# Block sums of ternary tiles during attention: from 16 matmuls a tile pair to GpSimd adds and two matmuls

### Which function is being tuned?

```python
# attention: x is LayerNormed, then
q, kv = (x @ W_q.T), (x @ W_kv.T)            # 16 heads of 128
qf, kvf = l2_normalize(fft(q)), cumsum(l2_normalize(fft(kv)), axis=seq)
x = x + layernorm(ifft(qf * kvf).real @ W_o.T)
# FFN, on layernorm(x):
def ternary(w):                               # groups of 64 along a row
    scale = clip(mean(abs(wg)), 1e-8)
    return clip(round(wg / scale), -1, 1) * scale
h = relu(x @ ternary(W_fc).T) ** 2
x = x + layernorm(rms_norm(h) @ ternary(W_proj).T)
```

### What was edited?

For the first 52 tiles (56 slots of attention less 4) GpSimd waits for the absolute values and adds halves: 1024, 512, 256 and 128 columns, each add waiting for the one before, in float32. It copies the 128 sums to bf16 (hi) and subtracts that from the sum into a second bf16 tile (lo). Two tiles' hi lie side by side, and so do their lo; TensorE then makes the sum over partitions by two accumulated matmuls of 128x256. The other 76 tiles keep the 16 matmuls. On GpSimd's queue the adds for a tile stand in the slot after its Abs, ahead of the store and the load of that slot.

```diff
+NSUM = NA - 4
...
+        ks = f32(138, 1024)
+        khl = [bf(203 + 0.5 * i, 256) for i in range(2)]
...
             def tern_pair(i):
...
-                pe.wait_ge(s_abs, 2 * p + 2)
+                pe.wait_ge(*((s_klo, 2 * p + 2) if 2 * p < NSUM else (s_abs, 2 * p + 2)))
...
+                if 2 * p < NSUM:
+                    for j in range(2):
+                        h = pe.matmul(bk(TERN_BANK)[:, 0:256], c_b4, khl[j], start=(j == 0), stop=(j == 1))
+                    h.then_inc(s_tsum, 1)
+                    return
...
+            def tern_ksum(t):
+
+                if not 0 <= t < NSUM:
+                    return
+                gp.wait_ge(s_abs, t + 1)
+                if t:
+                    gp.wait_ge(s_klo, t)
+                for lv, n in enumerate((1024, 512, 256, P)):
+                    a, b = (tab(t)[:, 0:n], tab(t)[:, n:2 * n]) if lv == 0 else (ks[:, 0:n], ks[:, n:2 * n])
+                    if lv:
+                        gp.wait_ge(s_ksum, 4 * t + lv)
+                    gp.tensor_tensor(ks[:, 0:n], a, b, op=ALU.add).then_inc(s_ksum, 1)
+                hi, lo = (x[:, t % 2 * P:(t % 2 + 1) * P] for x in khl)
+                gp.wait_ge(s_ksum, 4 * t + 4)
+                if t >= 2 and t % 2 == 0:
+                    gp.wait_ge(s_tsum, t // 2)
+                gp.tensor_copy(hi, ks[:, 0:P]).then_inc(s_khi, 1)
+                gp.wait_ge(s_khi, t + 1)
+                gp.tensor_tensor(lo, ks[:, 0:P], hi, op=ALU.subtract).then_inc(s_klo, 1)
...
                 for t in tern_ahead(i):
                     tern_load(t)
+                tern_ksum(i - 1)
                 t = i - 4
...
                 if qq == 29:
                     sp.wait_ge(s_qvst[0], 15 * NDMA)
+                    sp.wait_ge(s_klo, NSUM)
                     qv_load(0)
```

More of the change, by code:

```diff
@@ L184, in build_nc @@
         s_abs, s_sgn, s_tsum, s_tsop = sem("tern_abs"), sem("tern_sign"), sem("tern_sums"), sem("tern_scale")
+        s_ksum, s_khi, s_klo = sem("tern_ksum"), sem("tern_ksum_hi"), sem("tern_ksum_lo")
         s_tmk, s_tss, s_tpr = sem("tern_mask"), sem("tern_signscale"), sem("tern_product")
```

### What did one profiled run look like?

The page is one execution under the profiler, slowest core; times in us unless marked ns, Lnnn a source line. Parts: engine busy times, 40 slices in busy tenths (PEclk is TensorE's granted clock), DMA queues, the critical chain, the costliest instruction groups (busy, mean ns, idle before and its releaser), DMA issues.

```text
span 2903.3 us, 39204 instructions; the slowest of 8 cores (2886.2 to 2903.3 us)
## 1 busy us (share of the span) xinstructions
PE 2705.7 (93%) x13600; PEld 1294.1 (45%) x13600; DVE 1380.0 (48%) x1920; ACT 1113.5 (38%) x1329; POOL 198.2 (7%) x376
## 2 busy tenths in 40 slices
PE   3589999998998879999999999999999999999995
PEld 2245455553454444444444444444444444444442
DVE  4548788887576768885501213511213421113331
ACT  4557777776476778880001210001210001220001
POOL 0001111111000011210000000000000000000000
PEclk9899999999999999999999999999999999999998
DMA  7447888889588799995545675445754444754443
GB/s 192 100 75 146 160 161 162 162 169 193 159 236 240 214 225 225 222 244 190 179 155 174 215 239 185 151 153 161 231 181 153 153 152 147 230 167 153 153 152 102
DMA packets 175469, 512.42 MB, mean 176 GB/s; under 512 B 11312, under 2 KB 27696, under 8 KB 165552
## 3 DMA queue, kind: packets, MB, share of 16 engines
q0 software_dynamic: 53568, 192.96, 30.7%
q1 hardware_dynamic: 114800, 266.62, 28.8%
q10 hardware_dynamic: 6912, 50.33, 5.7%
HBM read 486.80 MB, written 115.34 MB: 207 GB/s over the span
## 4 chain that ended last, share of the span: by engine, by line
PE 83%; DVE 5%; ACT 4%; DMA 4%; issue 3%; ACTq 0%; DVEq 0%; POOL 0%; SPq 0%; POOLq 0%
PE pall L531 30%; PE pall L514 25%; PE pall L391 14%; PE pall L461 7%; PE pall L342 2%; DVE arena L558 1%; DMA arena<-xn 1%; DVE arena L561 1%; ACT arena L798 1%; PE pall L379 1%; ACT arena L804 1%; DMA arena<-qvs 1%; DMA arena<-wo 1%; ACT arena L824 1%; PE pall L356 1%
## 5 line engine op out<-in xcount | busy, mean ns | idle before, releaser
L514 PE MATMUL pall<-arena 128*128 128x512 bf16 x4096 | 895.5, 379 | 16.3 <-DVE arena L561 16.1
L531 PE MATMUL pall<-arena 128*128 128x512 bf16 x4096 | 885.3, 379 | 1.4 <-DVE arena L754 1.4
L514 PEld LDWEIGHTS pall<-arena 128*128 128x128 bf16 x4096 | 397.7, 98 | 505.0 <-issue 35.7
L531 PEld LDWEIGHTS pall<-arena 128*128 128x128 bf16 x4096 | 400.4, 98 | 484.0 <-issue 1.9
L391 PE MATMUL pall<-arena 128*128 128x512 bf16 x2048 | 499.5, 386 | 50.6 <-ACT arena L839 22.4
L754 DVE TENSOR_TENSOR arena<-arena 128x512 bf16<-128x512 bf16 x256 | 108.4, 424 | 568.5 <-ACT arena L1005 568.5
L1019 ACT CAST arena<-pall 128x512 bf16<-128x512 f32 x64 | 37.5, 586 | 851.9 <-DVE small L774 851.9
L1005 ACT ACTIVATE arena<-pall 128x512 bf16<-128x512 f32 x256 | 152.0, 594 | 527.7 <-PE pall L514 527.4
L391 PEld LDWEIGHTS pall<-arena 128*128 128x128 bf16 x2048 | 196.7, 99 | 265.2 <-issue 64.4
L798 ACT ACTIVATE arena<-arena 128x2048 bf16<-128x2048 bf16 x128 | 245.4, 1917 | 32.8 <-DMA arena<-w1t 14.4
L804 ACT ACTIVATE arena<-arena 128x2048 bf16<-128x2048 bf16 x128 | 245.3, 1917 | 16.2 <-issue 11.0
(11 more groups left out here) (68 smaller groups left out, 1517.2 us busy)
## 6 DMA issues: line engine op xcount, KB each, us to landing
arena<-w2s SPq DMA_DIRECT2D x128, 1024.0 KB, 5.1
arena<-w1s SPq DMA_DIRECT2D x98, 1024.0 KB, 5.2
arena<-xn ACTq DMA_DIRECT2D x32, 1024.0 KB, 9.2
arena<-w2t POOLq DMA_DIRECT2D x64, 512.0 KB, 8.6
w2s<-arena POOLq DMA_DIRECT2D x64, 512.0 KB, 4.1
arena<-w1t POOLq DMA_DIRECT2D x64, 512.0 KB, 17.4
w1s<-arena POOLq DMA_DIRECT2D x64, 512.0 KB, 18.3
x2s<-arena ACTq DMA_DIRECT2D x16, 1024.0 KB, 6.1
```

What stands on the lines that cost most here:

```text
L514: h = pe.matmul(b, w[:, o:o + P], x3[:, :, k, :], start=(k == 0), stop=(k == NK - 1))
L531: h = pe.matmul(b, h2[:, o:o + P], w[:, :, k8, :], start=(k == 0), stop=(k == NM - 1))
```

### How long did it take before?

| | |
|---|---|
| time, median of 3 | 2905.57 us (2895.37 to 2908.01) |
| profiled execution | 2904.79 us, span 2903.3 us on core 3 |
| granted TensorE clock, by core | 0.979 to 0.983 |
| PE busy | 2705.7 us, 93% |
| VectorE (DVE) busy | 1380.0 us, 48% |
| ScalarE (ACT) busy | 1113.5 us, 38% |
| GpSimd (POOL) busy | 198.2 us, 7%, 376 instructions |

### Did it help?

The kernel now needs 3.2% more time.

The changed kernel takes 2996.84 us (median of 4 runs, 2995.49 to 2998.81) against 2903.3 us for the kernel before (median of 4 as well): ratio 1.0321, 95% interval 1.0289 to 1.0353, so 3.2% or about 94 us slower. The profiled execution took 2996.06 us, its span is 2994.5 us on core 0, and the granted TensorE clock of the cores lies between 0.968 and 0.971.

What follows compares the result with a forecast made beforehand. TensorE bounded attention before; GpSimd and VectorE taking turns at SBUF would then lengthen slots by 1.8 us, 94 us in all, outweighing 43 us of saved matmuls (2862 us if nothing else moved). Forecast 3000 us, range 2863 to 3065.

Steps and rivals of the forecast that it cites:

- TensorE set the pace in attention: In the attention stage TensorE is the limiting engine, busy 96.2 of 100 us, with VectorE at 82.1.
- The bounds of GpSimd's time: GpSimd's adds for one attention tile, 2048 elements, take 2.8 to 5.5 us, one to two times VectorE's 1.35 ns an element.
- The sum by turns: In an attention slot, GpSimd's reads and VectorE's 5.9 us of two-SBUF-input work alternate: 8.7 to 11.4 us against 9.2.
- the handovers: Switches between ten or so GpSimd and VectorE instructions a slot add time; with them 1.8 us a slot, 94 us, expected.
- The matmuls' gain of 43 us: In attention, dropping 14 of 16 sum matmuls from each of 26 pairs, 0.119 us each, saves TensorE 43 us.
- The other side: GpSimd's adds slip into VectorE's gaps, TensorE keeps its pace, nearly all 43 us return: 2865 us; faster overall got 0.24.

### Why was the prediction right?

The prediction was 3000 us in a range of 2863 to 3065, and 2996.84 us was measured; slower was forecast with a chance of 0.68.

The main cause: GpSimd's adds and VectorE's instructions with two SBUF inputs take turns at SBUF, and the two together no longer fit into a slot of attention. The changed kernel is 94 us slower; with the adds reading a scratch tile and nobody waiting for their sums it is still 3.19% slower (3004.45 us). With memsets at the place of the adds, which only write and take 5.5 us a tile, as long as the adds undisturbed, it is 0.69% faster than the kernel before (2883.92 us in the profiled execution). In the changed kernel's trace VectorE's three ternary instructions average 2.03, 1.82 and 1.41 us instead of 1.22, and VectorE is busy 388 of 400 us. VectorE's multiplications with one input in PSUM and one in SBUF kept their length in the same slots (678 against 686 ns). That it is the reading of an add that blocks, and not the adding, is inferred from memsets, which block nothing, and from GpSimd's plain copy, which waits for VectorE as the adds do.

The Trainium skill (SBUF — State Buffer, "Who interferes with whom") states this contention between an instruction of VectorE with two SBUF inputs and one of GpSimd that reads, and says that one which only writes is spared. This case's traces agree: VectorE's compare averages 2.03 us beside adds and 1.22 us beside memsets.

Point by point:

- That TensorE set the pace in attention, with VectorE not far behind: right, and VectorE took over. VectorE went from 82.1 to 97.2 us busy in 100, TensorE from 96.2 to 79.1.
- The bounds of GpSimd's time, 2.8 to 5.5 us a tile from a VectorE add of 512 columns in 0.692 us: the upper bound was it. Undisturbed, the four adds, the copy and the subtraction take 5.5 us (4.74 + 0.29 + 0.43), and 7.7 us on average beside VectorE (2.43 + 1.65 + 1.19 + 0.89 + 0.70 + 0.80 = 7.66). An add of 1024 columns that VectorE did not hold up took 2.17 us, 2.1 ns a column. The Trainium skill (GPSIMD Engine Reference, 3.1 Elementwise) gives 4497 ns for an add of 2048 columns of float32, by estimate 2.2 ns each; this trace, whose wide add reads bf16, is near it.
- The sum by turns, 5.9 us of VectorE and up to 5.5 us of GpSimd against a slot of 9.2 us, from which 1.8 us a slot was forecast: right in kind, and lucky in its closeness. Slots grew from 9.1 to 11.0 us, 1.9 us each, over 52 tiles 99 us; 94 us were measured at the end. But the sum allowed anything from 0.5 us less to 2.2 us more a slot, 1.8 was picked between, and the handovers that were to come on top didn't show: in full turns 5.9 and 5.5 us make 11.4, and the slot took 11.0.
- The matmuls' gain of 43 us "on the path that sets the end": mis-sized, though it didn't touch the outcome. Without the adds the kernel gained 0.71%, about 21 us. Slots shrank from 9.1 to 8.6 us, and 28 us were there at the end of attention on the slowest core; 20 of these were gone by the second feed-forward group. That held for two of the eight cores of the profiled execution (6 and 7); core 0 kept 26 of its 27 us, but the slowest core counts. What took the time on those two stays open.
- The other side, that the adds slip into VectorE's gaps and 2865 us results: it fails on the reads. As an account of the adds' length alone it holds, since writes of 5.5 us a tile do slip in.

A part that the prediction left out: GpSimd's queue also issues the tiles' loads. Blocking stretches its work from 5.5 to 7.7 us a tile, and memsets of that greater length alone, without any blocking, make the kernel 2.03% slower (2969.01 us), since ScalarE then waits 124.6 us for tiles on their way in. In the changed kernel that wait is small (19.7 us in 150 to 640 us, beside 100.7 us for VectorE), so VectorE comes last there. With the adds on a scratch tile, behind the slot's load in GpSimd's queue and with nobody waiting for their sums, VectorE was again full, 381 of 400 us, and the kernel took 3026.66 us; with memsets of 7.7 us in their place it took 2969.29 us. How much the kernel would lose if only one of the two engines grew longer was not separated.

### What carries over to other kernels?

Before work goes to an idle GpSimd, add up, for the stage and not for the span, what it reads from SBUF and what VectorE does there with two SBUF inputs: 5.5 and 5.9 us didn't fit into 9.1 us, although each alone did. An engine at 7% of the span isn't free if its partner is at 82% in that stage and if its own queue issues the loads that the next step waits for. TensorE's time was cheaper here than GpSimd's adds: the 14 matmuls of a pair of tiles were 1.7 us of it by their busy time, and leaving them out gained about 0.8 us a pair (21 us over 26 pairs).

### What was not expected of the hardware?

- GpSimd's copy, which has one SBUF input, waits too: 1.10 us instead of 0.29 us while a VectorE multiplication ran (1.22 us alone, 1.47 us here).
- VectorE's scan, whose second input is one column repeated, is blocked as well when an add meets it: 1970 ns on average instead of 1252 with the adds behind the load; in the changed kernel it had mostly begun before the add that it met, and kept near its length, 1304 ns.
- A GpSimd memset of float32 took 1.81 us for 2048 columns and 1.28 us for 1408, and left VectorE's instructions at their length.
- The granted TensorE clock in 250 to 650 us went from 1.00 in the kernel before to 0.92, an average of its two levels (1.2 and 2.4 GHz), while TensorE was busy 80% instead of 96%; with the short memsets, TensorE 93% busy, it was 0.99. A matmul's latency went from 380 to 398 ns. It came with TensorE's waiting for others, and no run here shows it as a cause of the loss.
